# Two layers of sign convolution: band rows built on 28 partitions and sent through one DMA ring with x, and half of layer 0's signs compared by GpSimd

### What is the reference?

```python
def conv(x, kernel):                 # depthwise 3x3, SAME, NHWC
    xq = where(x >= 0, 1, -1); kq = where(kernel >= 0, 1, -1)
    return conv_general_dilated(xq, kq, (1, 1), 'SAME', feature_group_count=256)

def gn(v):                           # 32 groups of 8 channels, over H, W and the group
    return (v - mean(v)) / sqrt(var(v) + 1e-5)

# x: (16, 112, 112, 256) f32, kernels: (3, 3, 256, 1)
x = x + conv(gn(x), L0_conv_kernel)
x = x + conv(gn(x), L1_conv_kernel)
```

### What does the change do?

The rows are no longer built on one partition per channel and spread by the store; the taps are loaded onto 28 partitions (`row_taps`), each of which builds the whole row of all channels (`rows`), and a store writes 28 rows of consecutive bytes. The first part's store and band loads go through SyncE's queue, between the items of x, which are spread differently around them (1, 2 and 6 items ahead of the rows, the bands and the others, in place of 2, 4 and 8). VectorE signs and places the first part; GpSimd clears and signs the second, and VectorE places it between the signs of pair 0 and pair 1. From pair 2 on GpSimd compares the even items of layer 0 itself, ahead of its clip of the odd ones, and VectorE's line for them is gone.

```diff
--- before.py
+++ after.py
@@ -49,6 +49,7 @@
 OTHERS_AT = FIRST_BANDS + GAP
 BANDS = CC * CHANNEL_BANDS + GAP
 BAND_W = BANDS + GAP
+FIRST_ROW_W = M + OTHERS_AT
 ROW_W = M + BANDS + M
 BAND_ROWS = CC * LAYERS
 FIRST_ROWS = GROUP * LAYERS
@@ -67,9 +68,9 @@
 SINGLE_BLOCKS = 3
 SINGLE = SINGLE_BLOCKS * BLOCK
 LEAD = 4
-BEFORE_ROWS = 2
-BEFORE_BANDS = 4
-BEFORE_OTHERS = 8
+BEFORE_ROWS = 1
+BEFORE_BANDS = 2
+BEFORE_OTHERS = 6
 WARM_UP = (40, 14, 4)
 RING = 2
 SUMS = 8
@@ -100,8 +101,9 @@
         averager = sb("averager", [H, H], F32)
         idle = sb("idle", [H, M], BF16)
         taps = sb("taps", [BAND_ROWS, TAPS, TAPS], F32)
-        tap_rows = sb("tap_rows", [BAND_ROWS, BAND_ROW + 1], FP8)
-        zeros = sb("zeros", [COPIES, M], FP8)
+        row_taps = sb("row_taps", [COPIES, BAND_ROWS, TAPS, TAPS], F32)
+        rows = sb("rows", [COPIES, ROW_W], FP8)
+        zeros = sb("zeros", [1, GAP], FP8)
         tap_sums = sb("tap_sums", [BAND_ROWS, 3, TAPS], F32)
         sum_rows = sb("sum_rows", [BAND_ROWS, BAND_ROW + 1], FP8)
         slots = ctx.enter_context(nc.psum_tensor("slots", [M, SLOTS, GROUP, SLOT_PITCH], F32))
@@ -109,8 +111,14 @@
         taps_loaded = sem("taps_loaded")
         idle_set = sem("idle_set")
         zeros_set = sem("zeros_set")
+        first_rows_cleared = sem("first_rows_cleared")
+        other_rows_cleared = sem("other_rows_cleared")
+        row_taps_loaded = sem("row_taps_loaded")
+        first_taps_signed = sem("first_taps_signed")
+        first_taps_placed = sem("first_taps_placed")
+        other_taps_signed = sem("other_taps_signed")
+        other_taps_placed = sem("other_taps_placed")
         taps_signed = sem("taps_signed")
-        taps_placed = sem("taps_placed")
         tap_sums_ready = sem("tap_sums_ready")
         sum_rows_ready = sem("sum_rows_ready")
         first_rows_stored = sem("first_rows_stored")
@@ -133,6 +141,7 @@
         minus_means_ready = sem("minus_means_ready")
         sign0_ready = sem("sign0_ready")
         sign0_clipped = sem("sign0_clipped")
+        sign0_compared = sem("sign0_compared")
         conv0_ready = sem("conv0_ready")
         sign1_ready = sem("sign1_ready")
         conv1_ready = sem("conv1_ready")
@@ -189,14 +198,12 @@
 
             return p >= PAIRS - HALVED
 
-        def store_rows(queue, first, end, at, signal):
-            queue.dma_start(
-                band_rows[:, M + at:M + at + (end - first) * BAND_ROW].rearrange("r (c t) -> c r t", c=end - first),
-                tap_rows[first:end, 0:BAND_ROW].bitcast(BYTE).unsqueeze(1).broadcast_to([end - first, COPIES, BAND_ROW])
-            ).then_inc(signal, DMA)
-
-        def store_zeros(queue, at, count, signal):
-            queue.dma_start(band_rows[:, at:at + count], zeros[:, 0:count].bitcast(BYTE)).then_inc(signal, DMA)
+        def place_taps(first, end, at, signal):
+
+            row = rows[:, M + at:M + at + (end - first) * BAND_ROW].rearrange("r (c d t) -> r c d t", d=TAPS, t=PITCH)
+            for dy in range(TAPS):
+                nc.vector.tensor_scalar(row[:, :, :, TAPS - 1 - dy], row_taps[:, first:end, dy, :],
+                                     -4.0, None, ALU.mult, saturate=False).then_inc(signal, 1)
 
         def load_bands(queue, first, end, signal):
 
@@ -229,21 +236,25 @@
                 sp.dma_start(out[b, :, q * PAIR:(q + 1) * PAIR, channels, :], pair(p)[:, :, channels, :]
                              ).then_inc(stored[b % BUFFERS], DMA)
 
+            sp.dma_start(row_taps[:, :, :, :].rearrange("r c a b -> r (c a b)"),
+                         bass.AP(k.tensor, 0, [[0, COPIES], [1, BAND_ROWS * TAPS * TAPS]])).then_inc(row_taps_loaded, DMA)
             for i in range(BEFORE_ROWS):
                 load_first(i)
-            sp.wait_ge(first_rows_stored, 3 * DMA)
+            sp.wait_ge(first_taps_placed, TAPS)
+            sp.dma_start(band_rows[:, 0:FIRST_ROW_W], rows[:, 0:FIRST_ROW_W].bitcast(BYTE)).then_inc(first_rows_stored, DMA)
             for i in range(BEFORE_ROWS, BEFORE_BANDS):
                 load_first(i)
-            sp.wait_ge(first_bands, H // COPIES * DMA)
+            sp.wait_ge(first_rows_stored, DMA)
+            load_bands(sp, 0, OTHERS_AT - 1, first_bands)
             for i in range(BEFORE_BANDS, BEFORE_OTHERS):
                 load_first(i)
             sp.wait_ge(sum_rows_ready, 3)
             load_sums(sp, FIRST_ROWS, BAND_ROWS, OTHERS_AT, other_sums)
-            store_zeros(sp, ROW_W - M, M, other_rows_stored)
-            store_rows(sp, FIRST_ROWS, BAND_ROWS, OTHERS_AT, other_rows_stored)
+            sp.wait_ge(other_taps_placed, TAPS)
+            sp.dma_start(band_rows[:, FIRST_ROW_W:], rows[:, FIRST_ROW_W:].bitcast(BYTE)).then_inc(other_rows_stored, DMA)
             for i in range(BEFORE_OTHERS, SINGLE):
                 load_first(i)
-            sp.wait_ge(other_rows_stored, 2 * DMA)
+            sp.wait_ge(other_rows_stored, DMA)
             load_bands(sp, OTHERS_AT, BAND_W, other_bands)
             for b in range(SINGLE_BLOCKS, BUFFERS):
                 load(b)
@@ -273,6 +284,11 @@
                 for edge in (0, W + 1):
                     nc.gpsimd.memset(signs[layer][0:H, :, :, :, edge:edge + 1], beside).then_inc(constants_set, 1)
             nc.gpsimd.memset(averager[:, :], 1.0 / (H * W * GROUP)).then_inc(constants_set, 1)
+            nc.gpsimd.memset(rows[:, FIRST_ROW_W:].bitcast(U32), 0).then_inc(other_rows_cleared, 1)
+            pool.wait_ge(row_taps_loaded, DMA)
+            other_taps = row_taps[:, FIRST_ROWS:, :, :]
+            nc.gpsimd.tensor_scalar(other_taps, other_taps, 0.0, 0.5, ALU.is_ge, ALU.subtract
+                                    ).then_inc(other_taps_signed, 1)
             def clip0(i):
 
                 p = i // PAIR
@@ -281,11 +297,21 @@
                 nc.gpsimd.tensor_scalar(sign_of(0, i, slice(0, GROUP)), compared[:, :, :], 0.0, -1.0,
                                         ALU.min, ALU.max).then_inc(sign0_clipped, 1)
 
+            def sign0(i):
+
+                p = i // PAIR
+                pool.wait_ge(conv0_ready, p - RING + 1)
+                pool.wait_ge(means_taken, p - SLOTS + 1)
+                nc.gpsimd.tensor_scalar(sign_of(0, i, slice(0, GROUP)), item(i), mean0_of(i), 1.0,
+                                        ALU.is_ge, ALU.subtract).then_inc(sign0_compared, 1)
+
             for p in range(PAIRS):
                 if p >= 1 and p - 1 + SLOTS < PAIRS:
                     for i in range((p - 1 + SLOTS) * PAIR, (p + SLOTS) * PAIR):
                         if by_scalar(i):
                             clip0(i)
+                        else:
+                            sign0(i)
 
                 pool.wait_ge(conv_sum_ready, PAIR * (p + 1))
                 if p >= SUMS:
@@ -336,18 +362,11 @@
                                      bias=minus_means0[:, p % SLOTS, i % PAIR:i % PAIR + 1]).then_inc(compared_ready, 1)
 
             act.dma_start(taps[:, :, :], k.rearrange("c l a b -> (c l) a b")).then_inc(taps_loaded, DMA)
-            act.wait_ge(zeros_set, 2)
-            store_zeros(act, 0, M, first_rows_stored)
-            store_zeros(act, M + FIRST_BANDS, GAP, first_rows_stored)
-            act.wait_ge(taps_placed, TAPS)
-            store_rows(act, 0, FIRST_ROWS, 0, first_rows_stored)
-            sum_image(0)
-            act.wait_ge(first_rows_stored, 3 * DMA)
-            load_bands(act, 0, OTHERS_AT - 1, first_bands)
+            act.wait_ge(zeros_set, 1)
             act.wait_ge(sum_rows_ready, 3)
             load_sums(act, 0, FIRST_ROWS, 0, first_sums)
             summed = SLOTS * PAIR
-            for i in range(1, summed):
+            for i in range(summed):
                 sum_image(i)
 
             for p in range(PAIRS):
@@ -367,18 +386,20 @@
         def _(dve):
 
             nc.vector.memset(idle[:, :].bitcast(U32), 0).then_inc(idle_set, 1)
-            nc.vector.memset(tap_rows[:, :].bitcast(U32), 0).then_inc(zeros_set, 1)
+            nc.vector.memset(rows[:, 0:FIRST_ROW_W].bitcast(U32), 0).then_inc(first_rows_cleared, 1)
             nc.vector.memset(zeros[:, :].bitcast(U32), 0).then_inc(zeros_set, 1)
+            dve.wait_ge(row_taps_loaded, DMA)
+            first_taps = row_taps[:, 0:FIRST_ROWS, :, :]
+            nc.vector.tensor_scalar(first_taps, first_taps, 0.0, 0.5, ALU.is_ge, ALU.subtract
+                                    ).then_inc(first_taps_signed, 1)
+            dve.wait_ge(first_rows_cleared, 1)
+            dve.wait_ge(first_taps_signed, 1)
+            place_taps(0, FIRST_ROWS, 0, first_taps_placed)
+
             dve.wait_ge(taps_loaded, DMA)
             nc.vector.tensor_scalar(taps[:, :, :], taps[:, :, :], 0.0, 0.5,
                                     ALU.is_ge, ALU.subtract).then_inc(taps_signed, 1)
             dve.wait_ge(taps_signed, 1)
-            dve.wait_ge(zeros_set, 2)
-            row = tap_rows[:, 0:BAND_ROW].rearrange("c (d t) -> c d t", d=TAPS)
-            for dy in range(TAPS):
```

(28 more changed lines are left out.)

### What does the profiler show before the change?

The page is one execution under the profiler, slowest core; times in us unless marked ns, Lnnn a source line. Parts: engine busy times, 40 slices in busy tenths (PEclk is TensorE's granted clock), DMA queues, the critical chain, the costliest instruction groups (busy, mean ns, idle before and its releaser), DMA issues.

```text
span 244.9 us, 5175 instructions; the slowest of 8 cores (237.4 to 244.9 us)
## 1 busy us (share of the span) xinstructions
PE 181.9 (74%) x1666; PEld 166.7 (68%) x1666; DVE 176.2 (72%) x301; ACT 151.2 (62%) x287; POOL 41.9 (17%) x73
## 2 busy tenths in 40 slices
PE   7123778047007999998999999999989999998951
PEld 6112657046006888888888888888878888888851
DVE  0501277235005699999999999999999999999882
ACT  0313561640065788888888877888888888745410
POOL 8300010010012031112111122211121111222000
PEclk9755879858755899999999999999999999999995
DMA  5165999998999989999999999999995445444444
GB/s 130 27 148 115 252 58 164 213 160 119 230 255 237 286 343 247 291 319 340 274 381 302 360 360 279 315 301 305 318 300 196 134 134 164 149 157 156 155 147 131
DMA packets 10200, 54.79 MB, mean 224 GB/s; under 512 B 3230, under 2 KB 3678, under 8 KB 8606
## 3 DMA queue, kind: packets, MB, share of 16 engines
q1 hardware_dynamic: 9314, 53.68, 80.3%
q10 hardware_dynamic: 860, 0.77, 1.6%
HBM read 28.13 MB, written 26.31 MB: 222 GB/s over the span
## 4 chain that ended last, share of the span: by engine, by line
PE 38%; DMA 24%; issue 14%; ACT 12%; DVE 3%; SPq 2%; POOL 2%; ACTq 2%; POOLq 0%; DVEq 0%
PE slots L499 34%; ACT unread L325 12%; DMA blocks<-x 10%; DMA band_rows<-tap_rows 8%; PE slots L475 4%; DMA bands<-band_rows 3%; POOL pair_sums L294 2%; DMA taps<-k 2%; DVE blocks L436 2%; SPq L225 1%; SPq L205 1%; DVE signs L427 1%; DVE taps L373 1%; ACTq L205 1%; ACTq L324 0%
## 5 line engine op out<-in xcount | busy, mean ns | idle before, releaser
L499 PE MATMUL slots<-signs,bands 113*128 113x224 bf16 x1536 | 163.9, 268 | 10.4 <-DVE signs L427 4.2
L499 PEld LDWEIGHTS slots<-signs,bands 113*128 113x128 fp8e4 x1536 | 150.7, 101 | 17.9 <-issue 11.2
L313 ACT ACTIVATE unread<-blocks 112x896 bf16<-112x896 f32 x64 | 60.2, 946 | 35.8 <-DMA blocks<-x 30.0
L427 DVE SCALAR_TENSOR_TENSOR signs<-slots,means,blocks 112x448 bf16<-112x448 f32 x128 | 78.8, 679 | 3.8 <-DVE means L416 0.8
L325 ACT ACTIVATE unread<-slots 112x896 bf16<-112x896 f32 x64 | 58.0, 912 | 33.5 <-PE slots L499 33.5
L436 DVE TENSOR_TENSOR blocks<-blocks,slots 112x896 f32<-112x896 f32 x64 | 69.5, 1087 | 12.5 <-PE slots L499 9.6
L281 POOL TENSOR_SCALAR signs<-compared 112x896 bf16<-112x896 bf16 x30 | 28.5, 951 | 109.7 <-ACT compared L335 109.7
L475 PEld LDWEIGHTS slots<-pair_sums,averager 112*112 112x112 f32 x64 | 9.0, 182 | 42.9 <-issue 42.8
L475 PE MATMUL slots<-pair_sums,averager 112*112 112x4 f32 (+1 forms) x64 | 10.8, 240 | 36.1 <-POOL pair_sums L294 36.0
L335 ACT ACTIVATE compared<-blocks,minus_means 112x896 bf16<-112x896 f32 x30 | 31.0, 1034 | 4.3 <-DVE minus_means L418 4.3
L416 DVE COPY means<-slots 112x4 f32<-112x4 f32 (+1 forms) x32 | 5.0, 155 | 26.0 <-PE slots L475 26.0
(11 more groups left out here) (19 smaller groups left out, 15.3 us busy)
## 6 DMA issues: line engine op xcount, KB each, us to landing
out<-blocks SPq DMA_DIRECT2D x31, 784.0 KB, 9.2
blocks<-x SPq DMA_DIRECT2D x13, 1568.0 KB, 14.8
blocks<-x SPq DMA_DIRECT2D x12, 392.0 KB, 7.5
bands<-band_rows SPq DMA_DIRECT2D x4, 445.4 KB
out<-blocks SPq DMA_DIRECT2D x2, 392.0 KB, 3.1
bands<-band_rows ACTq DMA_DIRECT2D x4, 148.7 KB
band_rows<-tap_rows SPq DMA_DIRECT2D x1, 444.9 KB
band_rows<-tap_rows ACTq DMA_DIRECT2D x1, 148.3 KB
```

The lines of the kernel that those rows point to most:

```text
L313: nc.scalar.activation(unread[0][:, i % RING, :, :], item(i), ACT.Copy, accum_out=image_sum(i)).then_inc(image_sum_ready, 1)
L427: nc.vector.scalar_tensor_tensor(sign_of(1, i, channels), slot_of(i)[:, channels, :], mean1_of(i), item(i)[:, channels, :], ALU.add, ALU.i ...
L499: last = nc.tensor.matmul(slots[:, p % SLOTS, c, 0:PAIR * W], bands[:, at:at + M], signs[layer][:, p % RING, c, :, dx:dx + W], start=(laye ...
```

### What were the times without the change?

| | |
|---|---|
| time, median of 3 runs | 250.16 us (248.52 to 253.58) |
| profiled execution | 246.9 us, span 244.9 us on its slowest core |
| TensorE busy | 181.9 us (74%) |
| VectorE busy | 176.2 us (72%) |
| ScalarE busy | 151.2 us (62%) |
| GpSimd busy | 41.9 us (17%) |
| DMA | 54.79 MB, mean 224 GB/s |
| on the chain that ended last | PE 38%, DMA 24%, issue 14%, ACT 12% |

### Did it help?

New time over old: 0.9453, so faster.

The changed kernel takes 235.91 us (median of 4 runs, 234.78 to 237.76) against 250.38 us; the ratio is 0.9453, 95% interval 0.9358 to 0.9547. That is faster than the 240.5 us forecast and inside the range. Some executions of every kernel fall into a slower state, with a lower granted clock on the cores of a die; the ratios, and the medians in the experiments, are taken from the others.

A forecast was written before the change was run, and what follows sets the result against it. The prediction took the start as bound by transfers until items 12 to 15 land, then a loop of 5.59 us per pair; 5.7 us (second store) and 4 us (first store, gaps) gave 250.2 − 9.7 = 240.5 us, between 235 and 247.

The forecast's parts named there:

- The second store: Store of the band rows ahead of items 8 to 15: 8.2 us in short packets, 2.5 us as 28 long rows, 5.7 us saved.
- The first store and the gaps: At the start: first store from 4.74 to about 2.5 us, item 1 moving meanwhile, no wait for first bands; 4 us saved.
- The sum: Landing of items 12 to 15, the loop behind it and the end all move forward by about 9.7 us.
- The signs: In the loop, moving even items' signs to GpSimd takes 0.68 us per pair off VectorE; no gain or cost expected.
- GpSimd's price: In the loop, GpSimd's f32 compare was estimated at its clip's 0.95 us, about 1 us more work.
- The forecast end of both signs: In the loop, GpSimd starts at 145.2 us and ends both signs near 147.2, ahead of the subtraction at 149.49.
- The slow outcome: GpSimd's compare takes 4 us, passing the subtraction by 0.6 us, 17 us over 28 pairs: about 257 us; chance 0.07.

### Why was the prediction right, and where its sizes were off?

**The main cause.** Items 12 to 15 are the first block that comes in one load of four, behind the twelve single items and the second part of the bands in SyncE's queue. The kernel ends some 176 us after they have landed, whatever the start was like: on the slowest core it was 175.3 us before and 176.7 us after. In these two kernels and the four that took parts of the change it was 174.9 to 177.5 us on every core. The change lets them land at 59.5 us instead of 69.6 us in the profiled executions (mean of the cores 56.5 and 65.6 us). With the signs put back on VectorE, so that only the long rows and the single ring (rows, bands and x all through SyncE's queue, in the new order) remain of the change, the kernel took 234.72 us, 0.943 of the time before; with the signs moved alone it took 248.94 against 249.1 us, 0.999. Rows and ring carry the whole gain, and the rows most of it: the long rows in the old queues and order took 239.47 us, 0.961; the ring and its order with the old short rows took 246.50 us, 0.991.

**The second store, forecast to fall from 8.2 to 2.5 us: right.** This is the store of the rows of the last 24 channels; items 8 to 15 come behind it in the queue. With long rows and the old order it was done 2.5 us after item 6, item 7's transfer included; with short packets in the new ring it took 8.4 us, a factor of at least 8.4 / 2.5 = 3.4. Bytes are the same, 0.44 and 0.45 MB; what changed is packets of 339 bytes against rows of 16 KB. The packet records of the two traces agree: before, the 1,856 packets of 339 bytes took 168 us summed over the 16 DMA engines; after, the 56 packets that replace 1,792 of them took 37 us. The long rows are also read from 28 partitions once each, in place of one partition per row 28 times over; that was not tried apart from the length. The Trainium skill, in "DMA: Bandwidth & Descriptors", section Specifications, puts the smallest transfer for line rate at 512 bytes. The two runs agree with that in direction.

**The first store and the gaps, forecast at 4 us together: right.** The first store, that of the first 8 channels, fell from 4.74 to 2.2 us. Item 11, the last one ahead of the block, was summed from 37.44 us on instead of 47.77 us; less the 5.7 us forecast for the second store, 4.6 us of these 10.3 us remain for this term (an estimate by difference). The order by itself gives little as long as the packets are short, because the items behind them in the ring wait too: with the ring alone the first store took 6.05 us, and item 12 landed no more than 1 us earlier than before on the slowest core, and later in the mean of the cores. The filled gaps pay only with the long rows.

**The sum, 9.7 us forecast: right in the trace, too small in the time.** In the profiled executions the landing came 10.15 us earlier. The timed ratio 0.9453 is 0.0547 x 250.38 = 13.7 us, and the medians are 14.5 us apart. What was off was to take the one profiled execution before, 246.9 us, as typical of its kernel and to take its terms off the median of 250.2 us: it was 3.5 us below the median of the comparison, and the profiled execution after was 1.9 us above its own. Since the stretch behind the landing was nearly the same on all cores and in all profiles of kernels that kept TensorE's waits, the missing 4 to 5 us probably lie in landings that came later in the ordinary executions before, and earlier in those after; that was not shown, for those left no trace.

**The signs, forecast as worth nothing either way: right in the time, but with no slack left.** Before, one pair's period goes through layer 0's matmuls, ScalarE's two sums, GpSimd's subtraction, the means' matmul and back to TensorE. VectorE was 96% busy in this loop (26.85 of the 28 us from 113 to 141 us), which looks like a limit and is none: with the even signs left out everywhere, and TensorE's number of waits kept, the period was 5.62 us against 5.61 us before. The prediction also held that ScalarE's sum, and not VectorE, releases the subtraction. In the kernel after this is no longer so: the subtraction stands behind GpSimd's own clip, and the chain that ended last runs by VectorE's additions and GpSimd's compare and clip, 11.34 us for two pairs. That path is as long as the old one to within some hundredths of a microsecond per pair (median period 5.61 us after, 5.59 us with the signs back on VectorE). The prediction had counted on 2.3 us of slack there; that the path came out no longer than the old one is luck.

**GpSimd's price, estimated at 0.95 us: wrong by a factor of 3.5.** The clip of bf16 values was taken for an f32 compare, which took 3.29 us. The forecast end of both signs, 147.2 us, was also too early in itself: the clip waits for ScalarE and ended at 146.64 + 0.95 = 147.59 us before. The conclusion held only because the slack was just large enough: 145.2 + 3.29 + 0.95 = 149.4 us against the subtraction at 149.49 us before. In the kernel after, the clip ends as the subtraction begins, and the stretch behind the landing was 176.7 us in the mean of the cores, against 176.1 us with the signs back on VectorE. The slow outcome named in the forecast, a compare of 4 us, was 0.7 us away, and by the same sum the loss begins at 149.49 − 145.2 − 0.95 = 3.34 us, 0.05 us above what was measured: closer than the chance of 7% given to it suggests.

### What carries over to other kernels?

Find the transfer that everything waits for, and look at what stands ahead of it in its queue: 0.44 MB in 339-byte packets cost 8.2 us there, and 2.5 us as long rows, and this moved the end of the kernel. An engine that is 96% busy is no limit unless it is on the chain of the period; leaving its work out in one run, with all waits kept, tells. Before terms of one trace are taken off a median, see where that execution stands among the timed ones: here it was 3.5 us below the median. The price of an operation is not taken from another data type and another operation on the same engine.

### What was not expected of the hardware?

GpSimd needs 3.29 us for the compare and subtraction of 112 x 896 f32 values, which VectorE did in 0.68 us, but 0.95 us for a minimum and maximum of as many bf16 values: 4.8 and 1.4 times VectorE's time for its sign operation. The Trainium skill, "GPSIMD Engine Reference", section Engine selection, calls one-input elementwise work on GpSimd roughly line-rate. The clip comes near that, the compare does not, and there the measurement decides. VectorE's traffic does not look like the reason: at the start of the kernel after, GpSimd compared 28 x 432 f32 values in 1.64 us, 3.8 ns for each of the 432 against 3.7 ns in the loop, while VectorE did nothing (it was idle from 11.97 to 16.47 us, the compare ran from 11.93 to 13.57 us). Whether the data type or the operation makes the difference was not tried.

A wait of TensorE on a count reached long before lengthened the period by 0.12 us where it stands on the chain: 5.50 us without and 5.62 us with it, both without the even signs. The stretch behind the landing was 173.1 and 176.2 us in the mean of the cores, 3.1 us apart.

At the start, small operations of VectorE ended together with a memset of GpSimd beside them, in the timeline of the kernel after:

```profile
3.11 4.24 DVE L393 TENSOR_SCALAR row_taps<-row_taps 28x144 f32<-28x144 f32 x1 [0.40 <-DMA row_taps<-k]
4.13 3.13 POOL L281 MEMSET signs<- 17x3648 bf16 x1
...
8.09 3.86 POOL L287 MEMSET rows<- 28x4100 uint32 x1
...
9.81 2.16 DVE L413 TENSOR_SCALAR sum_rows<-tap_sums 64x3 fp8e4<-64x3 f32 x1
```

144 elements on each of 28 partitions took 4.24 us and ended at 7.35, just after the memset's 7.26 us; three elements on each of 64 took 2.16 us and ended at 11.97, with the memset's end at 11.95 us. In the kernel with the signs put back on VectorE the first of these operations began 0.48 us later and took 0.68 us, and the group behind it ended after the memset instead. The kernel before shows the same at its start: signing 64 x 9 taps took 1.36 us and ended at 7.29 us, with a memset's end at 7.26 us. The store of the first rows at 8.57 us stands behind the first of these operations. Why they end together is not shown, and moving the memsets was not tried.
